# A two-layer graph kernel: steps by node range split over ScalarE, GpSimd and VectorE, and layer 2's norms in PSUM

**Profile.** How to read it: one execution, slowest core, us unless ns; L and a number is a source line. 1 busy time by engine, 2 the same in 40 slices (tenths; PEclk the granted TensorE clock), 3 DMA queues, 4 the chain that set the end, 5 groups by cost and what they waited for, 6 DMA issues and landing times.

```text
span 1907.3 us, 22041 instructions
## 1 busy us (share of the span) xinstructions
PE 976.1 (51%) x4470; PEld 672.7 (35%) x4470; DVE 1424.3 (75%) x4160; ACT 796.9 (42%) x3432; POOL 1188.2 (62%) x1180
## 2 busy tenths in 40 slices
PE   4566666630005756766666677233433343333676
PEld 2233333310003434444444466122323333323565
DVE  7899999950006888888888899457767776777898
ACT  1000010100005767777767400067867776867200
POOL 1777777777767777777777200477777777774000
PEclk9999999999999776667666656555555555555555
DMA  8811212110011111111120033422222222221134
GB/s 264 260 52 50 54 46 56 45 46 17 16 22 21 17 17 20 17 18 20 17 27 13 6 93 101 114 47 52 45 42 51 56 46 42 51 51 19 39 104 129
DMA packets 268773, 105.18 MB, mean 55 GB/s; under 512 B 121824, under 2 KB 266848, under 8 KB 268640
## 3 DMA queue, kind: packets, MB, share of 16 engines
q1 hardware_dynamic: 205472, 69.38, 15.1%
q0 software_dynamic: 37632, 21.55, 6.3%
q10 hardware_dynamic: 25536, 12.85, 2.4%
HBM read 56.53 MB, written 47.17 MB: 54 GB/s over the span
## 4 chain that ended last, share of the span: by engine, by line
POOL 61%; issue 23%; DVE 9%; DMA 4%; DVEq 2%; PE 1%; POOLq 0%; SPq 0%
POOL msgs L408 21%; POOL h_rows L397 20%; POOL sorted_rows L380 20%; DVE oh L763 4%; DMA pay<-in_payload 3%; DVE spots L768 3%; DVEq L671 1%; PE acc L955 1%; DVE table L776 1%; DVEq L768 1%; DVE table L687 0%; DVEq L763 0%; DMA x<-table 0%; DMA msgs<-x,src_c 0%; DMA h_rows<-h,meta_i 0%
## 5 line engine op out<-in xcount | busy, mean ns | idle before, releaser
L955 PE MATMUL acc<-spots,oh 128*128 128x128 f32 x2352 | 565.5, 417 | 436.7 <-DVE oh L679 235.1
L447 ACT ACTIVATE spots<-msgs,in_block 128x32 f32<-128x32 f32 x3136 | 680.6, 306 | 142.5 <-DVE msgs L727 141.0
L955 PEld LDWEIGHTS acc<-spots,oh 128*128 128x128 f32 x2352 | 488.3, 308 | 551.9 <-DVE oh L679 243.3
L408 POOL DMA_INDIRECT msgs<-x,src_c x392 | 410.9, 1048 | 268.4 <-DMA x<-table 143.9
L380 POOL DMA_INDIRECT sorted_rows<-pay,rows_i x392 | 396.6, 1012 | 166.5 <-issue 127.1
L397 POOL DMA_INDIRECT h_rows<-h,meta_i x392 | 380.5, 971 | 123.6 <-issue 119.2
L687 DVE TENSOR_TENSOR table<-table,acc 128x128 f32 x784 | 220.8, 282 | 69.2 <-DVE table L687 61.8
L720 DVE TENSOR_TENSOR prod<-y,meta_i 128x576 f32<-128x576 f32 x196 | 147.6, 753 | 96.6 <-PE y L972 96.3
L964 PE MATMUL hT_ps<-ident,h_rows 128*128 128x128 f32 x98 | 41.6, 425 | 344.8 <-DMA h_rows<-h,meta_i 344.8
L924 PE MATMUL acc<-hot,k 128*128 128x208 f16 x390 | 139.2, 357 | 118.2 <-DVE hot L536 117.3
L541 DVE SCALAR_TENSOR_TENSOR junk<-k,bin_f,acc 128x208 f16<-128x208 f16 x392 | 164.2, 419 | 20.1 <-PE acc L929 17.7
(11 more groups left out here) (82 smaller groups left out, 1036.1 us busy)
## 6 DMA issues: line engine op xcount, KB each, us to landing
h<-d_cen ACTq DMA_DIRECT2D x28, 448.0 KB, 3.0
dx<-x SPq DMA_DIRECT2D x28, 448.0 KB, 3.7
table<-in_x SPq DMA_DIRECT2D x13, 896.0 KB, 6.3
x<-table SPq DMA_DIRECT2D x6, 1792.0 KB, 8.0
out<-table SPq DMA_DIRECT2D x6, 1792.0 KB, 8.1
pay<-in_payload SPq DMA_DIRECT2D x14, 602.0 KB, 5.8
sorted_rows<-pay,rows_i POOLq DMA_INDIRECT x392
h_rows<-h,meta_i POOLq DMA_INDIRECT x392, 2.4
```

The costliest lines, as they stand in the source:

```text
L408: pool.indirect_dma_start(msgs[:, t * FEAT:(t + 1) * FEAT], None, x1, bass.IndirectOffsetOnAxis(src_c[:, t:t + 1], 0))\
L447: last = nc.scalar.activation(spots[:, q % TURNS, j, c, :], msgs[:, t * FEAT:(t + 1) * FEAT], ACT.Copy, scale=in_block[:, t, c:c + 1])
L955: last = nc.tensor.matmul(acc[q % TURNS][:, j, :], oh[:, q % TURNS, j, :], spots[:, q % TURNS, j, :, :].rearrange("p c f -> p (c f)"), sta ...
```

**Timings so far.**

| What | us |
|---|---|
| median of 3 runs (1906.48 to 1910.41) | 1910.22 |
| the profiled execution, its own time | 1909.18 |
| its span | 1907.3 |
| PE busy | 976.1 |
| VectorE (DVE) busy | 1424.3 |
| ScalarE (ACT) busy | 796.9 |
| GpSimd (POOL) busy | 1188.2 |
| share of the chain that ended last: POOL | 61% |
| issue | 23% |
| DVE | 9% |

**Task.**

```
h = relu(layernorm(x))                      # x: 100000 nodes x 32 features
# layer 1, 50000 edges (src, dst), dst sorted
for le, ln, lo in COMBOS:                   # tensor product with edge harmonics sh, mixed by W
    base = einsum('ijk,ei,emj->emk', CG[le, ln, lo], sh[le], feats(h[src])[ln])
    msg[lo] += einsum('io,eik->eok', W[idx], base)
x = x + segment_sum(msg, dst)
# layer 2
h = relu(layernorm(x))
m = relu(h[src] + edge_attr_32)
x = x + (1 + eps) * h + segment_sum(m, dst)
```

**Modification.** Messages, the target's partition and the four block flags of an edge become one record of 37 columns (`recs`). In the steps by node range ScalarE copies four records, by register, into `stage`; GpSimd multiplies them out to `spots` in one operation; VectorE subtracts each window's first partition (`relate`) and compares all four tiles in one operation. The adds of layer 1's last three quads and layer 2's last two go between the first of these steps. In layer 2 the centred values, their sums and the partition numbers are kept in PSUM, and each add of a quad stands between two operations of the norms. The diff, cut to its core:

```diff
+REC = FEAT + 1 + BLOCKS
-        msgs = at("msgs", B, [P, TILES * FEAT])
+        recs = at("recs", B, [P, TILES, REC])
...
+        stage = at("stage", D + 16000, [P, TURNS, QUAD, REC])
+        rel = at("rel", D + 17792, [P, TURNS, QUAD])
...
+        d2_cen = y[0][:, :, :].rearrange("p b f -> p (b f)")[:, 0:GROWS * FEAT].rearrange("p (r f) -> p r f", f=FEAT)
+        cen = y[1][:, 0, :].rearrange("p (t f) -> p t f", f=FEAT)
+        iota_ps = y[1][:, 1, 0:P]
+        d2_sum, e_sum = (y[1][:, 1, P + 32 * n:P + 32 * (n + 1)] for n in range(2))
...
         # GpSimd
+            def spread_begun(layer):
+                for g in range(ENDS):
+                    q = QUADS + g
+                    pool.wait_ge(s["staged"], (layer - 1) * ENDS + g + 1)
+                    pool.wait_ge(merged[layer], q - TURNS + 1)
+                    nc.gpsimd.tensor_tensor(spots[:, q % TURNS, :, :, :],
+                                        stage[:, g % TURNS, :, 0:FEAT].unsqueeze(2).to_broadcast([P, QUAD, BLOCKS, FEAT]),
+                                        stage[:, g % TURNS, :, FEAT + 1:REC].unsqueeze(3)
+                                        .to_broadcast([P, QUAD, BLOCKS, FEAT]), ALU.mult).then_inc(spots_ready[layer], 1)
...
-                    pool.indirect_dma_start(msgs[:, t * FEAT:(t + 1) * FEAT], None, x1,
+                    pool.indirect_dma_start(recs[:, t, 0:FEAT], None, x1,
...
         # ScalarE
+            def stage_records(layer):
+                for g in range(ENDS):
+                    k = (layer - 1) * ENDS + g
+                    tiles = nc.values_load_multi_w_load_instructions(
+                        begin_tile[0:1, g * QUAD:(g + 1) * QUAD], engines=[ENG.Activation], min_val=0,
+                        max_val=TILES - 1, skip_runtime_bounds_check_because=SAFE)[1]
+                    wait(act, s["related"], k - TURNS + 1)
+                    wait(act, spots_ready[layer], QUADS + g - TURNS + 1)
+                    for j in range(QUAD):
+                        last = nc.scalar.activation(stage[:, g % TURNS, j, :].unsqueeze(1), recs[:, ds(tiles[j], 1), :],
+                                                    ACT.Copy)
+                    last.then_inc(s["staged"], 1)
...
         # VectorE
+                numbers = iota_p[:, :] if layer == 1 else iota_ps
...
+            def relate(layer, g):
+                k = (layer - 1) * ENDS + g
+                dve.wait_ge(s["staged"], k + 1)
+                if g >= TURNS:
+                    dve.wait_ge(hot_done[layer], QUADS + g - TURNS + 1)
+                nc.vector.tensor_tensor(rel[:, g % TURNS, :].unsqueeze(2), stage[:, g % TURNS, :, FEAT:FEAT + 1],
+                                        begin_part[:, g * QUAD:(g + 1) * QUAD].unsqueeze(2), ALU.subtract)\
+                    .then_inc(s["related"], 1)

             def begin_hots(layer, g):
                 q = QUADS + g
-                tiles = read_cols(begin_tile, g * QUAD, TILES - 1)
+                if g + 1 < ENDS:
+                    relate(layer, g + 1)
                 wait(dve, merged[layer], q - TURNS + 1)
-                for j in range(QUAD):
-                    w = g * QUAD + j
-                    t = tiles[j]
-                    nc.vector.tensor_scalar(oh[:, q % TURNS, j, :], iota_p[:, :], begin_part[:, w:w + 1],
-                                            part_all[:, ds(t, 1)], ALU.add, ALU.is_equal)
-                    message = msgs[:, ds(t * FEAT, FEAT)].unsqueeze(1).to_broadcast([P, BLOCKS, FEAT])
-                    block_of = in_block[:, ds(t, 1), :].rearrange("p t c -> p (t c)").unsqueeze(2)\
-                        .to_broadcast([P, BLOCKS, FEAT])
-                    last = nc.vector.tensor_tensor(spots[:, q % TURNS, j, :, :], message, block_of, ALU.mult)
-                last.then_inc(hot_done[layer], 1)
+                dve.wait_ge(s["related"], (layer - 1) * ENDS + g + 1)
+                nc.vector.tensor_tensor(oh[:, q % TURNS, :, :], iota_ps.unsqueeze(1).to_broadcast([P, QUAD, P]),
+                                        rel[:, g % TURNS, :].unsqueeze(2).to_broadcast([P, QUAD, P]), ALU.is_equal)\
+                    .then_inc(hot_done[layer], 1)
...
-            def ends(layer):
-                begin_hots(layer, 0)
-                begin_hots(layer, 1)
+            def ends(layer, last):
+                relate(layer, 0)
+                for g in range(TURNS):
+                    begin_hots(layer, g)
+                    q = QUADS - TURNS + g
+                    if q >= last:
+                        first = first_cols(q)
+                        for j in range(QUAD):
+                            add(layer, q, j, first)
                 for g in range(ENDS):
-                    if g + 2 < ENDS:
-                        begin_hots(layer, g + 2)
+                    if g + TURNS < ENDS:
+                        begin_hots(layer, g + TURNS)
                     add_windows(layer, g)
...
+                    if u == 0:
+                        hots()
+                        if norm:
                             edge_sum(n)
+                        add_late(0)
+                        if norm:
                             dense_sum(n)
+                        add_late(1)
...
         # TensorE, merge
-                if q < QUADS:
-                    pe.wait_ge(spots_ready[layer], q + 1)
+                pe.wait_ge(spots_ready[layer], q + 1)
```

More of the change, by code:

```diff
@@ L165, in build @@
         pay = at("pay", B, [P, TILES * ROW], i32)
-        msgs = at("msgs", B, [P, TILES * FEAT])
-        BX = B + TILES * FEAT * 4
+        recs = at("recs", B, [P, TILES, REC])
+        BX = B + TILES * REC * 4
         hT = at("hT", BX, [P, 2, P])
@@ L171, in build @@
         square = at("square", BX, [P, LOT_QUADS[0] * QUAD, FEAT])
[L172 to L178, removed]
+        d2_sq = at("d2_sq", BX + 2048, [P, GROWS, FEAT])
+        d2_var = at("d2_var", BX + 5632, [P, GROWS])
+        d2_std = at("d2_std", BX + 5760, [P, GROWS])
+        d2_rstd = at("d2_rstd", BX + 5888, [P, GROWS])
+        e_var = at("e_var", BX + 6016, [P, LOT_QUADS[0] * QUAD])
+        e_std = at("e_std", BX + 6080, [P, LOT_QUADS[0] * QUAD])
+        e_rstd = at("e_rstd", BX + 6144, [P, LOT_QUADS[0] * QUAD])
         BT = B + TILES * ROW * 4
@@ L196, in build @@
         feat_i = at("feat_i", BT, [P, 2, LOT_QUADS[0] * QUAD * FEAT], i32)
[L197 to L201, removed]
+        dx1 = at("dx1", BT + 4096, [P, GROWS, FEAT])
         C = B + 75264
@@ L211, in build @@
         begin_part = at("begin_part", C + 5696, [P, BINS])
-        part_all = at("part_all", C + 6528, [P, TILES])
         part_in = at("part_in", C + 8096, [P, TILES])
@@ L217, in build @@
         part_i = at("part_i", C + 11872, [P, PIECE], i32)
-        in_block = at("in_block", C + 12000, [P, TILES, BLOCKS])
+        dx = [at("dx0", C + 12000, [P, GROWS, FEAT]), dx1]
         bin_f = at("bin_f", C + 12000, [P, TILES])
@@ L258, in build @@
                  "hT_ready", "hT_copied", "y_ready", "y_used", "msg_ready",
-                 "x1_stored", "out_stored", "mix_ready", "consts_step"]
+                 "x1_stored", "out_stored", "mix_ready", "consts_step", "numbers", "staged", "related"]
         s = {n: sem(n) for n in names}
@@ L286, in rows @@
         def rows(t0, n):
-            return msgs[:, t0 * FEAT:(t0 + n) * FEAT].rearrange("p (t f) -> p t f", f=FEAT)
+            return recs[:, t0:t0 + n, 0:FEAT]
         def lot_quads(n):
@@ L363, in _ @@
                 wait(sp, dn[2]["centred"], n - 1)
-                sp.dma_start(dx[:, n % 2, :, :].rearrange("p (w c) f -> p w (c f)", c=BLOCKS),
+                sp.dma_start(dx[n % 2][:, :, :].rearrange("p (w c) f -> p w (c f)", c=BLOCKS),
                              by_window(x1)[:, n * GROUP:(n + 1) * GROUP, :]).then_inc(dx_in[n % 2], 16)
@@ L399, in _ @@
                     .then_inc(gathered[1][u], 16)
+            def spread_begun(layer):
[7 more added lines that the diff above has]
+                                        .to_broadcast([P, QUAD, BLOCKS, FEAT]), ALU.mult).then_inc(spots_ready[layer], 1)
+            spread_begun(1)
             pool.wait_ge(s["meta_step"], 6 * PIECES)
@@ L407, in _ @@
                 for t in range(t0, t0 + nt):
-                    pool.indirect_dma_start(msgs[:, t * FEAT:(t + 1) * FEAT], None, x1,
+                    pool.indirect_dma_start(recs[:, t, 0:FEAT], None, x1,
                                             bass.IndirectOffsetOnAxis(src_c[:, t:t + 1], 0))\
                         .then_inc(gathered[2][n % 2], 16)
+            spread_begun(2)
         @block.scalar
@@ L446, in spread_messages @@
                     for c in range(BLOCKS):
-                        last = nc.scalar.activation(spots[:, q % TURNS, j, c, :], msgs[:, t * FEAT:(t + 1) * FEAT],
-                                                    ACT.Copy, scale=in_block[:, t, c:c + 1])
```

(127 more changed lines are left out.)

**After the run.** Run time went down by 6.8%.

The changed kernel takes 1779.18 us (median of 4 runs, 1778.57 to 1789.79) against 1910.21: 131 us less, a ratio of 0.9316 with a 95% interval of 0.9264 to 0.9368. The profiled execution is the longest of the four: 1789.79 us, span 1787.9.

What follows compares the result with a forecast made beforehand. TensorE was taken to bound the steps by node range at 1.85 us. From 1910 us, 57 less for the steps, 4 more for filling the longer chain and 35 less for the gathers gave about 1822 us, range 1780 to 1865.

Steps and rivals of the forecast that it cites:

- TensorE then bounds the step: Steps by node range: TensorE sets the new pace, taken as 1.85 us a step, 57 us less over both layers.
- VectorE as the bound of the old steps: Steps by node range before the change: four compare-and-multiply pairs and one add of 0.67 fill the 2.43 us step.
- VectorE's new work: Changed steps: one compare of 0.68 us, the add of 0.67 and a small subtraction, some 1.5 us a step.
- The multiply on GpSimd: Changed steps: one GpSimd multiply of 512 columns, which no row prices; on VectorE the same work is four times 0.27.
- a multiply of about 2.9 us: Slower case: GpSimd's multiply alone at each step's start and gathers gaining nothing, 1959 us; chance of slower 0.04.
- small subtraction: Changed steps: the last part of VectorE's work beside compare and add, within some 1.5 us a step.
- The gathers: Layer 2: with one operand of norms and compares in PSUM, 392 gathers gain 0.09 us each, 35 us.
- adds between the norms' operations fill waits off the path: Layer 2: adds placed between the norms' operations only fill waits off the path; no term in the sum.
- The tail after the last gather: After layer 2's last gather: the tail is ScalarE's spreading and stays; no term in the sum.

**Why the prediction was wrong.**

The direction and the places of the gain were right; the time was 43 us too high (1822 against 1779.18), a little outside the range. Main cause of the measured outcome: in the steps by node range (49 a layer) VectorE's work fell from 2.43 to 1.27 us a step, and no other engine took its place as the bound, because TensorE's clock rose; besides, layer 2's gathers were no longer held up. In the profiled layer 1 a wait for GpSimd kept most steps at about 1.7 to 2.0 us. In the profiled execution (1787.9 us of span, 119.4 less) the two stretches with steps gave 26.3 and 52.2 us and the gathers 40.9.

- **The step that failed: "TensorE then bounds the step, at 1.78 to 2.08 us while its clock stays near the lower level".** The clock did not stay. In the steps before, merges started every 2.43 us and the granted clock was 0.54 to 0.61, near the lower level; in the steps after it was 1.00, the upper level, with merges every 1.27 to 2 us, and a merge took 1.13 us instead of 2.08. So TensorE did not bound the step; VectorE did, at 1.27 us where nothing blocked it. With every matmul of the steps done twice, which makes TensorE the bound at 1.79 us a step, the kernel took 1809.36 us, so this error is worth about 30 of the 43 us in the kernel as it is. The forecast carried a clock read in the old schedule over into the new one. Why the clock rose stays open: with the multiply put back on VectorE, merges started 1.87 us apart, TensorE was idle 0.74 us between them, and the clock was still 1.00.
- **VectorE as the bound of the old steps: right; it bounds the new ones too.** With the multiply put back on VectorE as one operation the step took 1.87 us and the kernel 1820.32 us, 41 us more, at the same upper clock. Without the move to GpSimd the change thus gains 90 of its 131 us. The forecast put VectorE's new work at some 1.5 us, the sum of three durations (0.68, 0.67 and 0.15); since each operation starts before the last has ended, a step takes 1.27.
- **The multiply on GpSimd, which the prediction left unpriced.** It took 1.05 us a step; the slower kernel that a multiply of about 2.9 us would have made did not come. The Trainium skill, "GPSIMD Engine Reference", section "Elementwise — side-by-side cycle accounting", gives about 2.6 cycles an element at 1.2 GHz, from which 1.11 us for 512 columns is an estimate; the trace agrees, with 1.05.
- **The "small subtraction" was not always small.** VectorE's subtraction of the windows' first partitions, four columns a step, reads two SBUF operands, and in layer 1's steps of the profiled execution it waited until GpSimd's multiply ended: 0.55 to 0.90 us instead of 0.15. With one operand moved to PSUM the kernel took 1763.45 us, 16 less, and its runs agreed within 4.5 us instead of 23. The prediction saw this conflict in the gathers and overlooked it where the change itself puts GpSimd and VectorE side by side. This worked against the first error: with 98 steps at 1.27 us instead of 1.85, and the gathers as measured, the forecast sum would be about 1759 us, an estimate to set beside these 1763.45.
- **The gathers: mechanism right for most of the gain, size a little low.** Layer 2's gathers were forecast to speed up by 35 us once VectorE's norms and compares read one operand from PSUM; 40.9 were measured. A gather's mean went from 1048 to 944 ns, the time of an undisturbed one. With the norms and the quads' compares back in SBUF the gathers took 524.6 us instead of 493.3 (534.2 before). That shows 31 of the 41 us; the other 10 fit the adds that now part VectorE's two-operand operations, which was not tried alone. If so, the forecast's "adds between the norms' operations fill waits off the path" was too quick: GpSimd waits for none of VectorE's results there, but its gathers ran up to 1833 ns beside VectorE's reads of two SBUF operands.
- **The tail after the last gather stayed, as forecast:** to the start of the last quad's merge it was 32.6 us before and 33.2 after.

**What to carry to other kernels.**

When TensorE is to become the bound, price it at both of its clock levels, since the level in the profile need not outlast the old schedule: here it went from 0.54 to 0.61 up to 1.00 in the same matmuls. When GpSimd gets work beside VectorE, look at each VectorE operation with two SBUF operands, the tiny ones too: one operand in PSUM took 16 us out of this kernel's steps and 31 of 41 out of its gathers. Where runs of one kernel spread, look for a stage that can settle into one of two rhythms, as the steps of the profiled executions did.

**What the runs showed of the hardware that was not expected.**

- A VectorE subtraction of four columns took from 143 to 1051 ns, by whether GpSimd was in its multiply. After the first ten steps or so each stage kept its rhythm to the end: in the profiled execution nearly all of layer 1's steps were blocked and nearly all of layer 2's free; with the norms back in SBUF it was the other way round (1.27 us a step in layer 1; 1.66 and 2.03 us in turn in layer 2). What decides the rhythm was not found, and the executions of about 1779 us were not profiled.
- Once the steps were under way, their matmuls ran at the upper clock level in all five kernels with the change (1.00), and mostly at the lower one in the kernel before (0.54 to 0.61), though there too each merge is eight matmuls of 128x128. What changed the level was not tried.
- With shorter steps the last store shows: from the last merge to the end 5.3 us passed before (1902.05 to 1907.3) and 8.7 after (1779.24 to 1787.9); in layer 2's steps after, about 220 GB/s were moving.
